# The first group's way to its scores in another order, its transposed scores in two halves of PSUM, and six multiplications of zeros

### What is the reference?

```python
x = x + lora(x)                          # per-sequence language: x @ A.T @ B.T + embedding
# attention from side tokens s (queries) to x (keys, values), 16 heads of 8
q = (s + b_self) @ Wq + bq
k = concat([x + b_prev, s + b_self]) @ Wk + bk
v = concat([x, s]) @ Wv + bv
score_prev = q . k[:l1] * SCALE          # masked by length: -inf
score_self = (q * k[l1:]).sum(-1) * SCALE
w = softmax(concat([score_prev, score_self]))
x = x + (w[:-1] @ v[:l1] + w[-1:] * v[l1:]) @ Wo + bo
x = x + gated sum of 1 expert and 2 shared MLPs     # 128 -> 512 -> 128
x = x + gated sum of 2 experts and 3 shared MLPs
```

### What does the change do?

The tables: in START, ten multiplications of zeros (`warm`) stand around `lora1` and six (`warm_v`) among the maxima; setup steps are cut into pieces with places of their own; the first scores (`half` 0 and 1) stand ahead of `self`; `E_first` and `E_half` take the place of `E`. In STEADY, `AV` 1 stands ahead of `E` 3. Group 0's low part of s is made on GpSimd, half of its key heads on ScalarE, the second pair's maxima heads on VectorE. `exp_banks` puts group 0's transposed scores in banks 0 to 3, 4 to 7, 4 to 7 and 2 to 5. VectorE's first steps wait for three small DMAs in place of four of which one is the constants' 257.5 KB.

```diff
-START = [a("load"), a("consts"), a("load_s"), a("lora1"), a("stage"), a("natural"), a("split_s"),
-         a("lora2"), a("split_x"), a("biases"), a("proj"), a("proj_v", 0), a("proj_v", 1), a("self"), p("load"),
-         *heads(a, "first_q"),
-         *[a("half", k) for k in range(4)], a("M", 0), a("half", 4), a("M", 1), a("half", 5), a("high_w", 0), a("high_w", 1),
+START = [a("load"), a("consts"), a("load_s"), *[a("warm", k) for k in range(7)], a("lora1"), *[a("warm", k) for k in range(3)],
+         a("stage"), a("natural"), a("lora2"), a("split_s"), a("masks"), a("low_w", 0), a("split_x"), a("ones"), a("biases"),
+         a("low_w", 1), a("pad"), a("proj"), a("first_k"), a("late_masks"), a("proj_v", 0), a("proj_v", 1), p("load"),
+         a("half", 0), a("half", 1), a("self"), *heads(a, "first_q"), a("half", 2), a("half", 3), a("M", 0), a("half", 4), a("M", 1), a("half", 5), *[a("warm_v", k) for k in range(6)], a("high_w", 0), a("high_w", 1),
          a("M", 2), a("M", 3), a("pair_exp", 0), a("pair_t", 0), a("half", 7), a("M", 4), a("pair_max", 0), a("half", 6),
-         a("M", 5), *[a("pair_heads", jj) for jj in range(J)], a("E", 0), a("X", 0), a("M", 7), a("X", 1), a("M", 6),
-         a("split_w", 0), a("split_w", 1), a("pair_exp", 1), a("weights"), a("E", 1), a("pair_t", 1), a("pair_max", 1),
-         a("weights_sum"), a("self_sub"), a("X", 2), a("X", 3),
-         *[a("pair_heads", J + jj) for jj in range(J)], a("AV", 0), a("E", 2), a("self_w"), a("X", 4),
-         a("AV", 1), a("fin", 0), a("rec", 0), a("rec", 1), a("X", 5),
-         a("E", 3), a("AV", 2), a("X", 6), a("X", 7), a("att", 0), a("AV", 3), a("fin", 1),
+         a("M", 5), *[a("pair_heads", jj) for jj in range(J)], a("E_first", 0), a("M", 7), a("M", 6),
+         a("pair_exp", 1), a("X", 0), a("weights"), a("split_w", 0), a("split_w", 1), a("E_first", 1), a("pair_t", 1),
+         a("pair_max", 1), a("self_sub"), a("X", 1), a("AV", 0), *[a("pair_heads", J + jj) for jj in range(J)],
+         a("weights_sum"), a("X", 2), a("X", 3), a("E_first", 2), a("self_w"), a("AV", 1), a("X", 4),
+         a("E_half", 0), a("fin", 0), a("rec", 0), a("rec", 1), a("X", 5), a("E_half", 1), a("X", 6), a("AV", 2), a("X", 7),
+         a("att", 0), a("AV", 3), a("fin", 1),
...
STEADY:
-     11: [a("E_keys", 2), f("hid", 0), a("E_max", 2), a("X", 4), f("logit", 0), a("X", 5), f("soft", 0), a("AV", 0), f("mix2"),
-          a("E", 3), a("X", 6), a("AV", 1)],
+     11: [a("E_keys", 2), f("hid", 0), a("E_max", 2), a("X", 4), f("logit", 0), a("X", 5), f("soft", 0), a("AV", 0), a("AV", 1), f("mix2"),
+          a("E", 3), a("X", 6)],
...
-        TABLES = [(ints[:, 2], langs), (ints[:, 0], lens), (const[:], consts), (ints[:, 1], labels)]
+        EARLY = [(ints[:, 2], langs), (const[:, 4 * P:], consts[:, 4 * P:]), (ints[:, 0], lens)]
+        TABLES = [(const[:, 0:4 * P], consts[:, 0:4 * P]), (ints[:, 1], labels)]
...
+        def pair_bank(c):
+            return bank_a[1] if c else bank_v
+
+        def exp_banks(i, k):
+            first = 2 * (k % 2) if i else (0, 2, 4, 6, 4, 6, 2, 4)[k]
+            return banks[:, first:first + 2]
...
+            nc.gpsimd.memset(x3[:, 0], 0.0).then_inc(setup_warm, 1)
...
+            def split_s(i, _):                      # GpSimd
+                if i == 0:
+                    pool.wait_ge(act_s2, 1)
+                    nc.gpsimd.tensor_tensor(s2_lo[:], s2[:], s2_hi[:].bitcast(F32), ALU.subtract).then_inc(pool_s2_lo, 1)
...
+            def warm(i, _):                         # TensorE
+                pe.wait_ge(setup_warm, 1)
+                nc.tensor.matmul(bank_o[:, 0:P], x3[:, 0], x3[:, 0], start=True, stop=True)
+
+            def warm_v(i, _):
+                pe.wait_ge(dve_max, 3)
+                nc.tensor.matmul(bank_v[:, 0:P], x3[:, 0], x3[:, 0], start=True, stop=True)
...
                 if k == 0:                          # half
                     pe.wait_ge(dve_k_heads, 1)
+                    pe.wait_ge(act_k_heads, J // 2)
+                    pe.wait_ge(act_proj, 3)
+                if k == 2:
+                    pe.wait_ge(act_proj, 4)
+                if k == 3:
+                    pe.wait_ge(act_proj, 5)
                     pe.wait_ge(act_self, 1)
-                    pe.wait_ge(act_proj, 5)
...
+            def first_e(b, heads_of, first):
+                for g in heads_of:
+                    rows = slice(J * DH * g, J * DH * (g + 1))
+                    nc.tensor.matmul(banks[:, first + g], keys[rows, b], q_heads[rows, :, b, :], start=True, stop=False)
+                if b == 0:
+                    pe.wait_ge(act_m_heads, J)
+                if b == 2:
+                    pe.wait_ge(dve_m_heads, J)
+                for g in heads_of:
+                    rows = slice(J * DH * g, J * DH * (g + 1))
+                    last = nc.tensor.matmul(banks[:, first + g], ones[rows], m_heads[rows, :, b, :], start=False, stop=True)
+                last.then_inc(pe_st, 1)
+
+            def E_first(i, b):
+                if b == 0:
+                    pe.wait_ge(act_first_q, J)
+                    pe.wait_ge(dve_max, 6)
+                elif b == 1:
+                    pe.wait_ge(dve_max, 8)
+                else:
+                    pe.wait_ge(act_exp, 4)
+                first_e(b, range(G), G if b else 0)
+
+            def E_half(i, upper):
+                pe.wait_ge(act_exp, 5 if upper else 2)
+                first_e(3, (2, 3) if upper else (0, 1), 2)
...
+            def first_k(i, _):                      # ScalarE
+                act.wait_ge(dve_keys, 1)
+                for jj in range(J // 2, J):
+                    nc.scalar.activation(flat(k_heads[:, jj]), flat(keys), ACT.Copy,
+                                         scale=head_mask[:, jj:jj + 1]).then_inc(act_k_heads, 1)
...
-            dve.wait_ge(tables_in, 16 * len(TABLES))
+            dve.wait_ge(early_in, 16 * len(EARLY))
...
+            def pair_heads(i, k):                   # VectorE
+                if k < J:
+                    return
+                dve.wait_ge(dve_mt, 1)
+                nc.vector.tensor_scalar(m_heads[:, k - J, 2:NB], mt[:, 2:NB].bitcast(F32), max_mask[:, k - J:k - J + 1], None,
+                                        ALU.mult).then_inc(dve_m_heads, 1)
```

More of the change, by code:

```diff
@@ L292, in cond_resid_kernel @@
         lora_in = sem("lora_in")
+        lora_b_in = sem("lora_b_in")
+        early_in = sem("early_in")
+        vec_in = sem("vec_in")
         tables_in = sem("tables_in")
@@ L302, in cond_resid_kernel @@
         setup_dve = sem("setup_dve")
+        setup_warm = sem("setup_warm")
         setup_nat = sem("setup_nat")
+        setup_low = sem("setup_low")
+        setup_masks = sem("setup_masks")
         setup_act = sem("setup_act")
@@ L330, in cond_resid_kernel @@
         act_first_q = sem("act_first_q")
+        act_k_heads = sem("act_k_heads")
         pe_pair = sem("pe_pair")
@@ L355, in cond_resid_kernel @@
         dve_mt = sem("dve_mt")
+        dve_m_heads = sem("dve_m_heads")
         dve_q_heads = sem("dve_q_heads")
@@ L368, in cond_resid_kernel @@
         dve_term = sem("dve_term")
+        pool_s2_lo = sem("pool_s2_lo")
         pool_vpad = sem("pool_vpad")
@@ L389, in attended @@
             c = 2 * half * P
-            bank = bank_o if isinstance(i, int) and i == 0 and pair else bank_v
+            bank = bank_v if i else bank_a[pair]
             return bank[:, c:c + 2 * P]
@@ L443, in value_bank @@
         def value_bank(i, keys_too):
+            if i == 0:
+                return bank_h[keys_too]
             if i == 1:
@@ L447, in value_bank, with self_bank @@
             return bank_a[3 if keys_too else 1]
+        def self_bank(i):
+            return bank_o if i == 0 else bank_a[0]
         def out_bank(j, o):
@@ L479, in constants @@
                 sp.dma_start(lora_a[:], loraA).then_inc(lora_in, 16)
-                for dst, src in WEIGHTS:
-                    sp.dma_start(dst, src).then_inc(weights_in, 16)
+                sp.dma_start(lora_be[:], loraBe).then_inc(lora_b_in, 16)
+                sp.dma_start(wraw[:], wqkvo).then_inc(weights_in, 16)
             def stage(i, _):
@@ L614, in mix3 @@
                 nc.gpsimd.tensor_tensor(x3[:], x3[:], term, ALU.add).then_inc(mixed3, 1)
-            run({"self": self_, "self_sub": self_sub, "self_w": self_w, "att": att,
+            run({"split_s": split_s, "self": self_, "self_sub": self_sub, "self_w": self_w, "att": att,
                  "split2": split2,
@@ L650, in lora2 @@
                 if isinstance(i, int) and i == 0:
-                    pe.wait_ge(weights_in, 16 * (len(WEIGHTS) + 1))
+                    pe.wait_ge(lora_b_in, 16)
                 wait(pe, dve_adapt, 2 * (i + 1))
@@ L655, in proj @@
             def proj(i, _):
-                if isinstance(i, int) and i == 0:
-                    pe.wait_ge(setup_act, 2)
-                    pe.wait_ge(setup_dve, 1)
+                if i == 0:
```

(104 more changed lines are left out.)

13 lines of the change are left out of this document (5 added, 8 removed).

### Where does the old version spend its time?

One profiled execution on the slowest core, in us unless ns is written; L12 is line 12 of the kernel. 1 busy time (PEld: TensorE's weight loads), 2 busy tenths in 40 slices (PEclk: granted clock), 3 DMA queues, 4 the chain that ended last, 5 costly groups with the idle time before them and its releaser, 6 DMA issues.

```text
span 671.0 us, 12383 instructions
## 1 busy us (share of the span) xinstructions
PE 634.1 (95%) x4620; PEld 473.0 (70%) x4620; DVE 398.6 (59%) x833; ACT 336.5 (50%) x542; POOL 135.8 (20%) x197
## 2 busy tenths in 40 slices
PE   4878979999999999999999999999999999999996
PEld 2436567567587767877587776877687775979795
DVE  4777861876466745666386655566466763652425
ACT  1663447454736375353745456362744547454342
POOL 1111011035102060024300260022500251006000
PEclk9878999999999999999999999999999999999998
DMA  7042216003161031603144040702225030513200
GB/s 270 0 159 94 95 50 199 20 1 127 32 203 66 32 126 54 214 1 125 34 138 130 3 156 6 235 29 73 86 93 175 1 127 17 188 65 127 71 9 16
DMA packets 20002, 61.15 MB, mean 91 GB/s; under 512 B 3236, under 2 KB 3688, under 8 KB 19944
## 3 DMA queue, kind: packets, MB, share of 16 engines
q1 hardware_dynamic: 19224, 60.05, 26.7%
q10 hardware_dynamic: 720, 0.32, 0.2%
HBM read 58.26 MB, written 2.10 MB: 90 GB/s over the span
## 4 chain that ended last, share of the span: by engine, by line
PE 82%; DVE 7%; ACT 7%; issue 2%; DMA 1%; ACTq 0%; POOL 0%; DVEq 0%
PE banks L825 13%; PE banks L858 13%; PE banks L623 12%; PE banks L628 11%; PE banks L624 11%; PE banks L749 4%; PE banks L696 4%; PE banks L775 4%; ACT probs L986 2%; PE banks L880 2%; ACT m_heads L991 2%; DVE m_nat L1237 1%; PE banks L758 1%; ACT h_hi L1044 1%; PE banks L685 1%
## 5 line engine op out<-in xcount | busy, mean ns | idle before, releaser
L1294 DVE SCALAR_TENSOR_TENSOR h_lo<-banks,h_hi 128x512 fp32r<-128x512 f32 x160 | 110.3, 690 | 132.2 <-ACT h_hi L1044 131.9
L1044 ACT ACTIVATE h_hi<-banks 128x512 fp32r<-128x512 f32 x160 | 95.6, 597 | 107.7 <-PE banks L628 103.7
L825 PEld LDWEIGHTS banks<-x,ring 128*128 128x128 f32 x768 | 94.5, 194 | 21.4 <-issue 11.6
L825 PE MATMUL banks<-x,ring 128*128 128x128 f32 x768 | 104.7, 282 | 3.8 <-DVE x L1282 2.3
L858 PE MATMUL banks<-h_ex,ring 128*128 128x128 f32 x768 | 103.6, 278 | 0.0
L858 PEld LDWEIGHTS banks<-h_ex,ring 128*128 128x128 f32 x768 | 94.5, 192 | 6.2 <-ACT h_ex L1041 2.1
L1237 DVE TENSOR_REDUCE m_nat<-banks 128x8 f32<-128x1024 f32 x64 | 76.7, 1218 | 29.2 <-PE banks L696 25.6
L1041 ACT ACTIVATE h_ex<-banks,wab_g 128x512 f32<-128x512 f32 x64 | 44.0, 688 | 77.0 <-PE banks L825 76.9
L986 ACT ACTIVATE probs<-banks 128x1024 f32<-128x1024 f32 x64 | 63.8, 1026 | 31.3 <-PE banks L758 31.3
L623 PE MATMUL banks<-x_hi,sh_hi 128*128 128x512 f32 (+1 forms) x168 | 74.2, 442 | 0.0
L623 PE MATMUL banks<-h_hi,sh_hi 128*128 128x512 f32 x160 | 70.1, 438 | 0.4
(11 more groups left out here) (173 smaller groups left out, 908.5 us busy)
## 6 DMA issues: line engine op xcount, KB each, us to landing
ring<-experts SPq DMA_DIRECT2D x96, 512.0 KB, 4.1
x<-xT SPq DMA_DIRECT2D x8, 256.0 KB, 2.9
s<-sT SPq DMA_DIRECT2D x8, 256.0 KB, 3.5
out<-x SPq DMA_DIRECT2D x7, 256.0 KB, 2.1
ring<-shared SPq DMA_DIRECT2D x3, 512.0 KB, 5.5
outs<-shared SPq DMA_DIRECT2D x2, 512.0 KB, 7.4
const<-consts ACTq DMA_DIRECT2D x1, 257.5 KB, 4.2
wraw<-wqkvo SPq DMA_DIRECT2D x1, 256.0 KB
```

The costliest lines, as they stand in the source:

```text
L825: last = nc.tensor.matmul(bank[:, cc * P:cc * P + P], ring[:, n % RING, cc * P:cc * P + P], src, start=True, stop=True)
L1044: nc.scalar.activation(dst, bank_h[u % 2], ACT.Relu).then_inc(act_unit, 1)
L1294: nc.vector.scalar_tensor_tensor(h_lo[:, u % 2], bank_h[u % 2], 0.0, h_hi[:, u % 2].bitcast(F32), ALU.max, ALU.subtract).then_inc(dve_lo, 1)
```

### What were the times without the change?

| what | value |
|---|---|
| median of 3 runs | 671.85 us (671.67 to 672.37) |
| the profiled execution | 673.02 us, span 671.0 us |
| mean granted TensorE clock | 0.985 |
| PE busy | 634.1 us (95%) |
| DVE busy | 398.6 us (59%) |
| ACT busy | 336.5 us (50%) |
| POOL busy | 135.8 us (20%) |

### What did the forecast say?

The prediction took TensorE to set the pace from the first expert unit on, so an earlier start moves the end equally. Start 9 us and steady groups 3 us: 671.85 - 9 - 3 = 660 us, range 656.5 to 664.5.

### Faster or slower?

Faster: a run takes 1.1% less time than it did.

| what | before | after |
|---|---|---|
| median | 671.98 us (671.67 to 672.37, 4 runs) | 665.06 us (664.25 to 665.12, 4 runs) |
| the profiled execution, span | 673.02 us, 671.0 us | 664.25 us, 662.4 us |
| mean granted clock | 0.985 | 0.990 |
| PE, DVE, ACT, POOL busy | 634.1, 398.6, 336.5, 135.8 us | 632.2, 398.2, 335.9, 137.6 us |

The ratio is 0.9894, 95% interval 0.9877 to 0.9911: the change saves 6.9 us. The busy times hardly move; what went is time in which TensorE waited. The span is cut into the same 40 slices, now of 16.6 us. Of TensorE's digits the first (4 to 7), the second (8 to 7), the fourth (8 to 9) and the sixth (7 to 8) change; the rest does not.

What follows compares the result with a forecast made beforehand.

Steps and rivals of the forecast that it cites:

- nearly all of TensorE's idle time ahead of the first expert unit: Whole span: TensorE is busy for 95%, and its holes lie almost all before the first expert unit at 53.3 us.
- the end follows the start: From the first expert unit on TensorE sets the pace, so the end moves by as much as that unit's start.
- the first projection: Start of the kernel, 15.06 us: smaller early transfers, the split on GpSimd and masks put behind gain 4 to 5 us.
- its reservation: Setup before the first projection: the permutation still waits for the constants, so the gain there is only 4 to 5 us.
- the first scores would start at about 17 us: First group: head copies shared with ScalarE and scores ahead of self scores; from 23.0 us, some 6 us gained by then.
- the time between the first scores and the first unit: First group: transposed scores use banks in turns, so exponentials overlap multiplications; 2 to 4 us gained.
- the eight score exponentials: First group, ScalarE: with two halves of banks they can run in about 8 us where they span 14.
- VectorE's order: First group: head copies, gate weights, splits, final sums and reciprocals in one order keep part of the exponentials' gain from arriving.
- the multiplications of zeros: Start, TensorE: they fill its waits, keep the clock up at best and save little themselves.
- the term of 3 us for the steady groups: Six steady groups: the second value product fills TensorE's 4.3 us wait ahead of the last keys' multiplication; 3 us gained.
- The start was counted at 9 us: All changes ahead of the first expert unit together: that unit starts about 9 us earlier.

### Why was the prediction right in its direction and wrong in its size?

The prediction gave 660.0 us with a range of 656.5 to 664.5; the kernel takes 665.06 us, against 671.98 before. The main cause of the measured 6.9 us is the earlier start of the first expert unit: 53.32 us before and 44.91 after in the two first traces, 52.39 and 45.24 in two other traces, one of the old first group and one of the new. From that unit to the end of the span the two first traces need 617.7 and 617.5 us.

- It read the profile of before as having nearly all of TensorE's idle time ahead of the first expert unit. Of 36.9 us only 18.8 lie there. That the end follows the start held all the same, as 617.7 and 617.5 us show.
- The prediction said that the first projection, which stood behind the labels' DMA and a queue of setup work on VectorE, would start 4 to 5 us earlier. It starts 4.3 us earlier (15.06 to 10.78). This was right, and so was its reservation: VectorE still waits for the constants and the labels until 8.95 us.
- It said that the first scores would start at about 17 us instead of 23.0. They start at 16.85. These 6.1 us are most of the gain. No run takes apart the pieces that brought them (the small early transfers, the split on GpSimd, the shared head copies, the scores ahead of the self scores); that they are the cause is argued from the chain of waits.
- It gave 2 to 4 us to the time between the first scores and the first unit. It was 2.3 us in the first pair of traces, and 1.1 us in the other. So some 1.2 us of it go with the granted clock that the old order met in the first trace: 0.50 from 36 to 40 us, where the other trace of the old order had 0.84. The prediction gave the clock no term. The two halves of PSUM are needed for the new start: with the transposed scores in one half again the unit starts at 46.97 us, 1.7 us later, and the time is 667.71 us, 2.5 us more than the 665.24 of the changed kernel measured again (some of that lies behind the unit, where the clock fell in that trace). The prediction had the eight score exponentials on ScalarE run through in 8 us and VectorE's order cap that. They span 9.9 us, and 14.2 before. What shows is one step narrower: with one half, the transposes of the second pair's maxima stand behind a multiplication that waits for banks, and VectorE begins its long tail at 33.49 us instead of 31.75.
- It said that the multiplications of zeros would save little. Without all sixteen the time is 665.72 us against 665.24, and the first scores come 0.5 us later. Among the maxima the granted clock is 1.00 with the zeros and 0.72 without, from 26 to 32 us, but that saves nothing, since both kernels need 28.0 us from the first scores to the first expert unit.
- The step that failed is the term of 3 us for the steady groups: in six of them TensorE waited 4.3 us for score exponentials, a ready value product was moved into that wait, and 3 us were counted for it. The product did fill the wait, but the period of a group fell from 77.39 to 77.30 us only, 0.5 us in six groups, and with this swap alone in the kernel before it fell to 77.31. Right behind that wait stood another, which would have let TensorE go on only 0.1 us sooner: the next expert unit needs VectorE's mixing, which needs the gates' exponential, which stands on ScalarE behind two 1 us exponentials of scores. After the swap TensorE waits 4.9 us for the mixing. With that exponential moved ahead of one of them as well, the period is 76.47 us and the kernel takes 659.94 us: this second chain was the limit.

The start was counted at 9 us and came at 8.4 or 7.15, by which traces are taken. With measured terms the sum is 671.98 - 8.4 - 0.5 = 663.1 us by the first two traces. The other 2 us lie mostly in which executions were profiled: the profiled one of before was 1.0 us above its median, that of after 0.8 us below. With the other pair of starts the gain is 7.15 + 0.5 = 7.7 us, which gives 664.3 us. The range held neither the overcount of 2.5 us in the steady groups nor this difference.

The Trainium skill, "Perfetto Trace Analysis", section "Optimization Strategy", says to look for gaps on the engine one optimizes and to find which semaphore blocks it there. The trace agrees as far as the first wait: the profile's list of waits named ScalarE's exponentials, and the wait did end with them. The 4.9 us that came in its place show that the next instruction's own chain has to be followed too.

### What carries over to other kernels?

Before counting a wait as gain, take the next instruction that stands behind it on the same engine and follow its inputs: the gain ends where that chain ends, here 0.1 us on. Look in that chain for a small instruction that stands in an in-order queue behind large ones it does not need; here moving the 0.2 us gate exponential past one 1 us exponential was worth 5 us, on top of a swap that by itself had given 0.5. And a profiled start is one sample: two traces of the same start differed by 0.9 us, with another granted clock in it, as much as the terms that were being added up.

### What did the runs show of the hardware?

- Multiplications of zeros ahead of the data let the first product run nearly twice as fast. Without them the first LoRA product took 1.97 us, behind seven of them 1.07. The granted clock in the profile's rows is 1.00 in both at that point, so at the start it is read from durations: without the zeros the projection's multiplications stand 0.43 us apart from 12 to 14 us at a shown clock of 1.00, and in the changed kernel they stand 0.43 us apart there at a shown 0.50. The Trainium skill, "TensorE: Matmul & The Clock Gate", section "What's actually happening", says that "the default state is throttled, and activity releases the throttle"; the pair of times agrees. In the end all sixteen were worth about 0.5 us of 665.
- A group in the steady part can meet a fall of the clock: one of five periods in one trace took 79.0 us and not 77.4. Behind a wait of 0.71 us the keys' multiplication took 2.00 us where it takes 1.14, and the granted clock was 0.50 from 174 to 176 us. The same kernel's other groups, with the same waits, did not show it. Two executions of that kernel without a trace differ by as much (667.8 and 665.67 us). What decides it was not tested.
